# Two pairs of sequences in turn: from equal steps in a loop to a fixed order with half a period between them

### Which function is being tuned?

```python
h = jnp.concatenate([fourier(x), txt], axis=1)          # (32, 192, 64), float32
h = h + attention(layernorm(h))                         # one head, softmax over 192 keys
h = h + slices(layernorm(h))                            # 8 heads: softmax over 64 slices, slice means,
                                                        # attention among the slices, spread back to tokens
h = h + recurrence(layernorm(h))                        # S = S*decay + (S @ -kk) b^T + v k^T for every token, o = S r
h = h + experts(layernorm(h))            # router picks 2 of 8 experts, all 8 are computed
```

### What was edited?

`rolled` is replaced by `staggered`, which has no loop: it writes out every step of all 16 pairs on every engine. Each step gets a phase, its position in the chain over all engines; step `phase` of pair n has the time `period * (n // 2) + lag * (n % 2) + phase`, and every engine does its steps in the order of these times, the lower pair first where they are equal. Attention has lag 9 and period 17, slices 13 and 27, recurrence 33 and 64. The router of the experts has lag 0 and period 6. The loops of the experts themselves become plain Python loops, and so do all others of the four blocks.

```diff
-def rolled(m, s, nth, nprep, steps, before=lambda: None, values=None):
+def staggered(m, s, nprep, lag, period, steps, before=lambda: None):
     def program(eng):
         before()
         eng.wait_ge(m.weights, 16 * m.n_weights)
         eng.wait_ge(s.prep, nprep)
-        with eng.Fori(0, NP // 2) as it:
-            m.turn = it
-            if values:
-                for v in values(it):
-                    eng.wait_ge(m.weights, v)
-            for step in steps:
-                for k in range(2):
-                    step(eng, 2 * it + k, k)
+        for time, n, step in sorted(((period * (n // 2) + lag * (n % 2) + phase, n, step)
+                                     for n in range(NP) for phase, step in steps), key=lambda entry: entry[0:2]):
+            m.turn = n // 2
+            step(eng, n, n % 2)
     return program
...
+    r = lambda steps, before=lambda: None: staggered(m, s, NPREP, 9, 17, steps, before)          # attention
+                tensor=r([(1, turn_x), (3, project), (6, scores), (9, turn_probs), (11, heads), (13, turn_out), (15, project_out)]),
+                scalar=r([(2, copy_xt), (4, copy_qk), (8, exponent), (14, copy_ot)]),
+                vector=r([(0, normalise), (5, copy_v), (7, centre), (10, copy_pt), (12, divide), (16, add_out)], prep))
...
+    r = lambda steps, before=lambda: None: staggered(m, s, NPREP, 13, 27, steps, before)         # slices
+    loop = r([(1, turn_x), (4, logits), (8, gather), (9, turn_weights), (12, turn_z), (14, slice_tokens), (16, slice_qv),
+              (18, slice_scores), (21, turn_probs), (23, slice_out), (25, spread)])
+                scalar=r([(2, copy_xb), (3, copy_xt), (6, exponent), (10, copy_wt), (15, copy_st), (17, copy_qv),
+                          (20, exponent_slices), (22, copy_pt)]),
+                vector=r([(0, normalise), (5, centre), (7, weigh), (11, slice_means), (13, copy_zt), (19, centre_slices),
+                          (24, divide), (26, add_out)], weights_vector))
...
+    LEV, CHU, END = 18, 38, 56                                                                   # recurrence
+    r = lambda steps, before=lambda: None: staggered(m, s, NPREP, 33, 64, steps, before)
+    levels = lambda i, f: [(LEV + 4 * j + i, with_index(f, j)) for j in range(5)]
+    chunks = lambda i, f: [(CHU + 6 * c + i, with_index(f, c)) for c in range(CH)]
+                tensor=r([(1, turn_x), (4, project), (7, second), (12, cumulate), (15, matrices)]
+                         + levels(0, level_a) + levels(2, level_b) + chunks(0, right_side) + chunks(2, solve) + chunks(4, advance)
+                         + [(END, bonus), (END + 4, turn_out), (END + 6, project_out)]),
+                scalar=r([(5, copy_proj_act), (9, sigmoids), (10, root), (13, decays), (16, copy_tokmaj), (END + 2, square), (END + 5, copy_ot)]),
+                vector=r([(0, normalise), (2, copy_xf), (3, mix), (6, copy_proj_dve), (8, rates), (11, finish_rates), (14, keys), (17, mask)]
+                         + levels(1, level_a_copy) + levels(3, level_b_sub)
+                         + chunks(1, copy_right) + chunks(3, copy_u) + chunks(5, keep_state)
+                         + [(END + 1, group_norm), (END + 7, add_out)], prep),
+                gpsimd=r([(END + 3, group_root)], lambda: nc.gpsimd.wait_ge(m.ln.rstd, TURNS * nth)))
```

More of the change, by code:

```diff
@@ L924, in add_out @@
         nc.vector.tensor_tensor(pair(H, n), pair(H, n), bank(k, 1)[:, 0:ROW], ALU.add).then_inc(s.free, 1)
+    r = lambda steps, before=lambda: None: staggered(m, s, NPREP, 9, 17, steps, before)
     return dict(sync=sync, zero=zero,
-                tensor=rolled(m, s, nth, NPREP, [turn_x, project, scores, turn_probs, heads, turn_out, project_out]),
-                scalar=rolled(m, s, nth, NPREP, [copy_xt, copy_qk, exponent, copy_ot]),
-                vector=rolled(m, s, nth, NPREP, [normalise, copy_v, centre, copy_pt, divide, add_out], prep))
+                tensor=r([(1, turn_x), (3, project), (6, scores), (9, turn_probs), (11, heads), (13, turn_out), (15, project_out)]),
+                scalar=r([(2, copy_xt), (4, copy_qk), (8, exponent), (14, copy_ot)]),
+                vector=r([(0, normalise), (5, copy_v), (7, centre), (10, copy_pt), (12, divide), (16, add_out)], prep))
 def common(nc, ctx):
@@ L1272, in slices @@
     s.outb = ctx.enter_context(nc.semaphore("sl_outb"))
-    r = lambda steps, before=lambda: None: rolled(m, s, nth, NPREP, steps, before)
-    loop = r([turn_x, logits, gather, turn_weights, turn_z, slice_tokens, slice_qv, slice_scores, turn_probs, slice_out, spread])
+    r = lambda steps, before=lambda: None: staggered(m, s, NPREP, 13, 27, steps, before)
+    loop = r([(1, turn_x), (4, logits), (8, gather), (9, turn_weights), (12, turn_z), (14, slice_tokens), (16, slice_qv),
+              (18, slice_scores), (21, turn_probs), (23, slice_out), (25, spread)])
     def tensor(pe):
@@ L1280, in slices @@
     return dict(zero=zero, sync=sync, tensor=tensor,
-                scalar=r([copy_xb, copy_xt, exponent, copy_wt, copy_st, copy_qv, exponent_slices, copy_pt]),
-                vector=r([normalise, centre, weigh, slice_means, copy_zt, centre_slices, divide, add_out], weights_vector))
+                scalar=r([(2, copy_xb), (3, copy_xt), (6, exponent), (10, copy_wt), (15, copy_st), (17, copy_qv),
+                          (20, exponent_slices), (22, copy_pt)]),
+                vector=r([(0, normalise), (5, centre), (7, weigh), (11, slice_means), (13, copy_zt), (19, centre_slices),
+                          (24, divide), (26, add_out)], weights_vector))
 class Link:
@@ L1485, in combine @@
         nc.vector.tensor_tensor(h, h, red[k][:].rearrange("p c d -> p (c d)"), ALU.add).then_inc(s.free2, 1)
-    r = lambda steps, before=lambda: None: rolled(m, s, nth, NPREP, steps, before)
+    r = lambda steps, before=lambda: None: staggered(m, s, NPREP, 0, 6, steps, before)
     def tensor(pe):
-        r([turn_x, router])(pe)
+        r([(1, turn_x), (3, router)])(pe)
         pe.wait_ge(s.xta, NP)
         pe.wait_ge(s.gates, 9)
-        with pe.Fori(0, NP // 2) as it:
+        for it in range(NP // 2):
             for k in L2:
@@ L1505, in scalar @@
     def scalar(act):
-        r([copy_xt])(act)
+        r([(2, copy_xt)])(act)
         exps(act)
-        with act.Fori(0, NP) as n:
+        for n in range(NP):
             for e in range(E):
@@ L1512, in vector @@
     def vector(dve):
-        r([normalise, pick], prep)(dve)
+        r([(0, normalise), (5, pick)], prep)(dve)
         gates(dve)
@@ L1518, in vector @@
         add_biases(dve, 0, 0)
-        with dve.Fori(0, NP // 2 - 1) as it:
+        for it in range(NP // 2 - 1):
             for k in L2:
@@ L1529, in vector @@
             combine(dve, NP - 2 + k, k)
-    return dict(sync=sync, tensor=tensor, scalar=scalar, vector=vector, gpsimd=r([keep_xt], zero_xt), zero=zero)
+    return dict(sync=sync, tensor=tensor, scalar=scalar, vector=vector, gpsimd=r([(4, keep_xt)], zero_xt), zero=zero)
 def second_norm(nc, m, s):
@@ L1993, in with_index @@
         return lambda eng, n, k: f(eng, n, k, j)
[L1995 to L2002, removed]
@@ L2004, in recurrence @@
-    return dict(sync=sync, zero=zero,
[L2005 to L2010, removed]
+    LEV, CHU, END = 18, 38, 56
```

### What did one profiled run look like?

How to read it: one execution, slowest core, us unless ns; L and a number is a source line. 1 busy time by engine, 2 the same in 40 slices (tenths; PEclk the granted TensorE clock), 3 DMA queues, 4 the chain that set the end, 5 groups by cost and what they waited for, 6 DMA issues and landing times. The chain is left out here.

```text
span 2880.0 us, 64661 instructions
## 1 busy us (share of the span) xinstructions
PE 2086.2 (72%) x27721; PEld 1578.8 (55%) x27721; DVE 1595.2 (55%) x3257; ACT 1085.7 (38%) x1776; POOL 138.9 (5%) x83
## 2 busy tenths in 40 slices
PE   5598778977798769927875677675666666634897
PEld 3465656565666656305664466464555555534675
DVE  7366655666566646223345544546666666653444
ACT  6346754575456645622322223322111111101343
POOL 7000000000000000000001000001000000013000
PEclk8799888998899889967777888887777777765999
DMA  3200000000000000020000000000000000000001
GB/s 131 74 2 3 3 2 34 3 3 2 34 1 4 3 1 2 1 46 16 0 0 1 0 0 0 0 0 1 1 0 0 0 0 0 0 0 0 0 0 22
DMA packets 20574, 28.05 MB, mean 10 GB/s; under 512 B 16689, under 2 KB 18738, under 8 KB 19317
## 3 DMA queue, kind: packets, MB, share of 16 engines
q1 hardware_dynamic: 20408, 25.55, 3.1%
HBM read 23.45 MB, written 2.10 MB: 9 GB/s over the span
## 5 line engine op out<-in xcount | busy, mean ns | idle before, releaser
L570 ACT ACTIVATE fno_V<-ps,fno_wb_col 128x512 f32<-128x512 f32 x256 | 164.3, 687 | 210.3 <-DVE fno_XS L518 210.3
L518 DVE BATCH_NORM_STATS2 fno_XS<-ps 128x6 f32<-128x512 f32 x256 | 165.9, 690 | 131.5 <-PE ps L472 131.5
L318 DVE COPY fno_stage<-ps 128x512 f32<-128x512 f32 x200 | 138.2, 692 | 136.4 <-PE ps L225 131.7
L286 ACT ACTIVATE fno_XS<-ps 32x288 f32<-32x288 f32 x256 | 171.6, 670 | 45.2 <-PE ps L253 36.7
L283 DVE COPY fno_XS<-ps 32x288 f32<-32x288 f32 x256 | 171.8, 671 | 27.9 <-PE ps L253 17.9
L472 PEld LDWEIGHTS ps<-fno_iy,fno_XS 48*128 48x128 f32 x2048 | 124.2, 187 | 103.9 <-issue 103.9
L292 ACT ACTIVATE fno_V<-fno_V,fno_agg 128x512 f32<-128x512 f32 x192 | 148.3, 808 | 13.4 <-PEq L2025 12.0
L472 PE MATMUL ps<-fno_iy,fno_XS 48*128 48x128 f32 x2048 | 148.7, 285 | 0.0
L469 PE MATMUL ps<-fno_V,fno_conv 64*64 64x512 f32 x1024 | 139.4, 614 | 0.7
L225 PE MATMUL ps<-fno_ident,fno_V 128*128 128x128 f32 x768 | 136.0, 305 | 3.2 <-ACT fno_V L292 2.9
L236 PE MATMUL ps<-fno_fy,fno_stage 128*32 128x48 f32 x6400 | 116.9, 218 | 13.4 <-DVE fno_stage L318 7.2
(11 more groups left out here) (371 smaller groups left out, 4532.3 us busy)
## 6 DMA issues: line engine op xcount, KB each, us to landing
fno_W<-in_modes SPq DMA_DIRECT2D x4, 2304.0 KB, 8.4
fno_V<-in_zero SPq DMA_DIRECT2D x2, 2800.0 KB
out<-H SPq DMA_DIRECT2D x6, 256.0 KB, 4.7
H<-in_txt SPq DMA_DIRECT2D x4, 256.0 KB, 5.8
fno_V<-in_zero SPq DMA_DIRECT2D x2, 400.0 KB
fno_V<-in_grid SPq DMA_DIRECT2D x2, 336.0 KB
fno_XS<-in_x SPq DMA_DIRECT2D x1, 512.0 KB
fno_V<-in_lifts SPq DMA_DIRECT2D x1, 512.0 KB
```

The costliest lines, as they stand in the source:

```text
L286: return nc.scalar.activation(dst, src, ACT.Copy)
L318: nc.vector.tensor_copy(VB[t % 3].rearrange("p t n -> p (t n)"), ps[:, t % 3, :]).then_inc(s_vb, 1)
L518: nc.vector.bn_stats(stats[:, unit(p, s, e), :], ps[:, 4 + 2 * (s % 2) + e, :]).then_inc(s_st, 1)
L570: act.activation(V[:, 2 * p + e, 512 * s:512 * (s + 1)], ps[:, 4 + 2 * (s % 2) + e, :], ACT.Identity, bias=wb_col[:]).then_inc(s_vw, 1)
```

### How long did it take before?

| | before |
|---|---|
| time, median of 3 | 2889.42 us |
| the profiled execution, its time | 2881.75 us |
| its span | 2880.0 us |
| TensorE busy | 2086.2 us (72%) |
| VectorE busy | 1595.2 us (55%) |
| ScalarE busy | 1085.7 us (38%) |
| granted TensorE clock, mean of the span | 0.836 |

### What was predicted before the run?

A turn was taken as bounded by a chain of hand-overs between engines, not by an engine. From 2889 us, slices +46, recurrence +56 and attention -20 gave 2971, forecast as 2970 us, range 2880 to 3050.

### What happened to the run time?

Slower: a run takes 11.4% more time than it did.

The changed kernel takes 3222.2 us (median of 4 runs, 3212.62 to 3226.14) against 2886.61 us for the kernel before (median of 4, with one run more than above): a ratio of 1.1143, 95% interval 1.1092 to 1.1194. The profiled execution took 3226.14 us, with a span of 3224.3 us.

A forecast was written before the change was run, and what follows sets the result against it.

The forecast's parts named there:

- the recurrence, put at +56 us: Recurrence stage: halves of 38 us and 60 for the last pair give 630 us against 574, so +56.
- attention, put at -20 us: Attention stage: TensorE's waits get filled, about 2.5 us a turn, so -20 us.
- the change was taken to act on none of the operations: Three stages: the change acts on none of their operations and removes only loop instructions, priced at nothing.
- The half period: Staggered stages: a half lasts one pair's front part plus what the other pair's instructions hold up in the fixed order.
- a forecast of 46: Slices stage: 15 halves of 30 us, plus 45, less 6, give 489 us against 443, so +46.
- One reading: Slices, merged order: turn_weights and turn_z of the newer pair queue behind slice_out and spread; half estimated at 30 us.
- The recurrence's half of 38 us: Recurrence: one pair alone reaches level 3's end in about 37 us, an estimate; a half was put at 38.
- ScalarE's table loads doubled as forecast: Recurrence, ScalarE: each pair gets its own two table loads.
- TensorE's waits are filled: Attention: TensorE's waits, 2.0 us for the exponent among them, are filled, saving about 2.5 us a turn.
- Loop instructions priced at nothing: Three stages' loops: removing loop instructions gains nothing, as the next normalise starts 0.3 us after the last add.
- The way to the other side: Older pair's work fits into waits: slices -38 us, recurrence level, attention gives 20, so 2831 us; faster had chance 0.18.

### Why was the prediction wrong?

The prediction was 2970 us (2880 to 3050), slower by 81 us; it is slower by 336 us. The direction held, the size did not. Two terms carry most of the miss: the recurrence, put at +56 us, came to +183, and attention, put at -20 us, came to +88. Behind both stands one step: the change was taken to act on none of the operations, so that TensorE's durations were kept, and a lower clock was no term of the sum. In these two stages the same matmuls were busy for 176 us longer.

**The main cause of the measured outcome is the merged order of two pairs half a period apart.** With the same written-out code and all lags set to 0 (equal steps: both pairs take each step together), the kernel took 2878.6 us, against 3222.2 us with the lags; nothing else differs between the two. Each engine takes its steps strictly in the written order. With equal steps, an engine does the same step for both pairs back to back while the next engine follows one pair behind, and the waits fall together. With half a period between them, a long step of one pair stands in front of a ready step of the other: in attention, `project` of the newer pair was ready at 1409.35 us and started at 1413.67, behind the other's `heads`. Of that cost a large part comes through TensorE's clock, as below.

**The half period is set by the front part of one pair and what the other holds up: right for slices, its size helped by luck.** The prediction put a half at 30 us, 24 for the pair's own front part and 6 for what the other pair holds up; the trace has 31.3 and 30.9. The first pair, which has no other beside it, took 26.6 us at a granted clock of 0.66, so the first part was put too low and the second too high. The stage grew by 79 us against a forecast of 46. From the first normalise to the last add it took 516 us where 489 were forecast: a first half of 26.6 instead of 24 us, 14 halves of 31.3 instead of 30, and a last pair of 51.7 instead of 45. The other 6 us are in the kernel before, which took 437 us for this and not 443. One reading was half wrong: in every second half `turn_weights` goes ahead of the older pair's `slice_out`, not behind it. Slices nearly keep their clock (0.83, against 0.87 with all lags 0), so this stage shows the order most nearly by itself: it is 94 us longer than with all lags 0, 34 of them longer busy time of TensorE and 60 idle time. TensorE's waits for the exponent of the attention among the slices rose from 13.0 us before the change to 45.0.

**The recurrence's half of 38 us: what sets it was right, its size wrong.** The prediction gave one pair about 37 us to the end of level 3 and left 1 us for what the other pair holds up, where it gave the slices 6. The first pair, with no other beside it, took 41.7 us at a granted clock of 0.62; the 15 halves took 46.1 us in the mean, and the last pair 68 instead of 60. The stage grew by 183 us instead of 56. In the stage the granted clock fell from 0.76 to 0.62 and the same matmuls were busy for 502 us instead of 371. Matmuls that nothing reads, put into TensorE's waits, brought the clock to 0.78 and the stage from 763 to 716 us. So part of the loss is the clock; with the same added matmuls half a period stayed 72 us longer than equal steps, and the full share of each stays open. ScalarE's table loads doubled as forecast, from 16 to 32 of 1283 ns. The trace shows little behind these 20 us: VectorE waits for the root behind the first load of a pair for 0.9 us in the whole stage, and no wait for the exponents behind the second is seen. The Trainium skill, "ScalarE: Activation LUTs", in "What ACT_TABLE_LOAD costs", gives about 1283 ns for one load; the trace agrees.

**Attention's -20 us: wrong in sign.** The step that failed is "TensorE's waits are filled". They were not: TensorE's waits for the exponent rose from 16.0 to 43.2 us over the stage, and the stage from 209.6 to 297.3. The prediction never laid out the merged order of attention by its rows, as it did for the slices. Most of this stage's loss comes through the clock, which fell from 0.77 to 0.63: the 18 matmul records of `heads` took 4.1 us at 1.2 GHz and 2.2 us at 2.4 GHz. With added matmuls that nothing reads, 8 of them in front of each `turn_probs`, the clock was 0.94 and the stage 234.6 us, 62.7 us less although work was added; equal steps with the same matmuls took 210.0 us. So of the 70.6 us between half a period and equal steps in this stage (297.3 and 226.7), 24.6 are left at the higher clock.

On the clock in general, TensorE's busy share does not tell it: after the change attention has TensorE busy for 71% at a granted clock of 0.63, the slices for 62% at 0.83. The Trainium skill, "TensorE: Matmul & The Clock Gate", Part 1, says that "the default state is throttled, and activity releases the throttle"; attention agrees, 0.63 without and 0.94 with the added matmuls.

**Loop instructions priced at nothing: nearly right in size.** Without loops and without lag the kernel took 2878.6 us against 2887.8 by the medians (ratio over all runs 0.9933, 0.9893 to 0.9974). More than loop instructions went, though: written out, attention has 1 table load of 1283 ns instead of 8, and the experts 1 instead of 16. So the 7.5 us that the part from the last norms on gained in the changed kernel cannot be put down to the loop instructions alone; ScalarE was busy for 19.5 us less there.

**The way to the other side**, the older pair's work fitting into waits, came true for single waits and not in sum: in the recurrence TensorE's wait for the group norm fell from 61.6 to 3.7 us, but its waits in the levels grew by more (41.6 us where there were none, and 82.9 instead of 49.1). With one pair wholly after the other the kernel took 3782 us; half a period saves 560 us of that, equal steps save 904, the differences of the clock included.

### What carries over to other kernels?

When engines take their steps in a fixed order, a lag between two streams is worth only what the merged order of every engine makes of it: lay the steps out by their durations, not by their count, and look for long steps of the one in front of ready steps of the other. No run here tried an order laid out by durations. Equal steps are already a pipeline of two streams one step apart, with long runs of TensorE at a time. Price the new waits at the lower TensorE clock: an order that scatters its work can stretch the same matmuls by a third (371 to 502 us here).

### What did the runs show of the hardware that was not expected?

Adding work that nobody reads made a stage faster: 208 more matmuls (416 records) in attention took it from 297.3 to 234.6 us, by raising the granted clock from 0.63 to 0.94. In the recurrence with equal steps, added matmuls raised the clock from 0.76 to 0.84 and the stage still grew, from 575.9 to 665.7 us. And the same order of the same matmuls showed two clocks, in one profiled execution each: attention with equal steps ran at 0.77 in the loop and at 0.67 written out, 209.6 against 226.7 us. The loop also has a table load in every turn that the written-out code lacks; what tips the clock was not tried.
